# A graph attention layer on one core: stores and reloads between a tile's two transposes, one flipped piece fewer, the kept rows of x read in two parts

**Trace summary.** The page is one execution under the profiler, slowest core; times in us unless marked ns, Lnnn a source line. Parts: engine busy times, 40 slices in busy tenths (PEclk is TensorE's granted clock), DMA queues, the critical chain, the costliest instruction groups (busy, mean ns, idle before and its releaser), DMA issues. The chain is left out here.

```text
span 445.1 us, 9244 instructions
## 1 busy us (share of the span) xinstructions
PE 431.7 (97%) x3772; PEld 388.7 (87%) x3772; DVE 411.6 (92%) x420; ACT 405.9 (91%) x327; POOL 269.7 (61%) x163
## 2 busy tenths in 40 slices
PE   6999999899999999999999999999999999999995
PEld 5888898789999999999999999999999999988884
DVE  4999999999999999999999899999999999999761
ACT  3959989999999999999999999999999999999930
POOL 0000131457777777777777577677776666699860
PEclk9999999999999999999999999999999999999999
DMA  7993789999999999999999999999999999999995
GB/s 239 400 419 130 130 263 299 295 275 286 263 280 264 249 283 271 289 304 270 280 304 275 277 263 258 290 271 277 267 277 285 284 287 275 288 195 198 205 190 138
DMA packets 166650, 117.84 MB, mean 265 GB/s; under 512 B 149840, under 2 KB 162512, under 8 KB 162512
## 3 DMA queue, kind: packets, MB, share of 16 engines
q1 hardware_dynamic: 166064, 117.26, 99.6%
q10 hardware_dynamic: 544, 0.00, 0.1%
HBM read 75.83 MB, written 4.19 MB: 180 GB/s over the span
## 5 line engine op out<-in xcount | busy, mean ns | idle before, releaser
L343 POOL TENSOR_SCALAR dsum<-den,sigma 128x1 f32<-128x1 f32 x32 | 58.7, 1835 | 132.2 <-ACT e L452 132.2
L587 DVE CUSTOM_DVE_ANT_0 e<-mask,nd_row 128x4096 f32<-128x4096 bf16 x30 | 132.7, 4422 | 0.1
L846 PE MATMUL ps<-h_hi,eT 128*128 128x256 f16 x568 | 125.7, 273 | 2.6 <-DMA eT<-rows 2.1
L847 PE MATMUL ps<-h_lo,eT 128*128 128x256 f16 x568 | 125.7, 272 | 0.0
L864 PE MATMUL ps<-h_hi,eT 128*128 128x256 f16 x456 | 124.3, 273 | 0.0
L866 PE MATMUL ps<-h_hi,eT 128*128 128x256 f16 x456 | 124.3, 273 | 0.0
L865 PE MATMUL ps<-h_lo,eT 128*128 128x256 f16 x456 | 124.3, 273 | 0.0
L358 POOL TENSOR_TENSOR rstd<-veps,powers 128x1 f32<-128x1 f32 x32 | 115.3, 3602 | 10.9 <-DVE veps L634 10.6
L452 ACT ACTIVATE e<-e,ebias 128x4096 f32<-128x4096 f32 x32 | 118.8, 3714 | 2.5
L444 ACT ACTIVATE e<-e,s_col 128x4096 f32<-128x4096 f32 x32 | 118.4, 3702 | 0.0
L614 DVE TENSOR_TENSOR rows<-e,rows 128x2048 f16<-128x2048 f32 (+1 forms) x32 | 72.4, 2262 | 1.3 <-ACT rows L470 1.1
(11 more groups left out here) (79 smaller groups left out, 439.3 us busy)
## 6 DMA issues: line engine op xcount, KB each, us to landing
e<-in_adj_dram SPq DMA_DIRECT2D x32, 2048.0 KB, 8.8
eT<-in_x_dram SPq DMA_DIRECT2D x8, 512.0 KB, 8.7
out_dram<-o_sb SPq DMA_DIRECT2D x32, 128.0 KB, 7.8
xr<-in_x_dram SPq DMA_DIRECT2D x24, 128.0 KB, 8.4
eT<-rows SPq DMA_TRANSPOSE x64, 4.9
early<-in_x_dram SPq DMA_DIRECT2D x1, 1024.0 KB, 10.3
early<-in_L_gnn_W_dram SPq DMA_DIRECT2D x1, 256.0 KB, 3.1
ident<-in_identity_dram SPq DMA_DIRECT2D x1, 64.0 KB, 2.9
```

Of the source, the lines that this page charges most:

```text
L587: nc.vector.tensor_tensor_reduce(out=e32[:, t % NS, :], in0=mask[:], in1=nd_row[:], scale=1.0, scalar=3e38, op0=ALU.add, op1=ALU.min, accu ...
L846: nc.tensor.matmul(sums, hiT[:, j, :], h_hi[:, j, :], start=(j == 0), stop=False)
L847: nc.tensor.matmul(sums, hiT[:, j, :], h_lo[:, j, :], start=False, stop=False)
```

**Old kernel.**

| | before |
|---|---|
| time, median of 3 executions (lowest to highest) | 448.56 us (446.95 to 448.88) |
| the profiled execution's own time | 446.85 us |
| its span | 445.1 us |
| TensorE matmuls busy | 431.7 us (97%) |
| VectorE busy | 411.6 us (92%) |
| ScalarE busy | 405.9 us (91%) |
| GpSimd busy | 269.7 us (61%) |
| DMA | 117.84 MB, mean 265 GB/s |

**Computes.**

```python
# x: 4096 x 256 f32, adj: 4096 x 4096 int32 of 0 and 1, W: 256 x 256, a1 and a2: 256
h = x @ W.T
src = h @ a1
dst = h @ a2
e = leaky_relu(src[:, None] + dst[None, :], negative_slope=0.2)
e = where(adj == 0, -9e15, e)
attention = softmax(e, axis=1)
y = x + attention @ h
out = (y - mean(y)) / sqrt(var(y) + 1e-5)      # over the 256 columns of a row
```

**Modification.** A flipped piece is taken from tile 16, so that every tile from 2 to 27 has two. In the SyncE program the store of tile t - 5 and the reload of x for tile t now stand between the hi and the lo transpose of tile t, for all tiles; before, the reload stood ahead of the hi transpose, and the store behind the load of adj (with another order in the last tiles). The 1 MB read of the eight kept tiles of x, which stood behind load 5, becomes two reads of 512 KB: one behind load 3 of adj, ahead of tile 0's transposes, the other in the turn of tile 6. Each has a semaphore of its own.

```diff
     TURNS = [2 if t < 1 or t >= NT - 4 else 0 if t == 1 else 1 for t in range(NT)]
-    FLIPS = [(4, 3 if t in (16,) else 2, 0)[n] for t, n in enumerate(TURNS)]
+    FLIPS = [(4, 2, 0)[n] for t, n in enumerate(TURNS)]
...
-        x_kept_in = sem("x_kept_in")
+        x_kept_in = [sem(f"x_kept_in{part}") for part in range(2)]
 
         def wait_for_x(engine, t):
             if t in KEPT:
-                engine.wait_ge(x_kept_in, 16)
+                engine.wait_ge(x_kept_in[KEPT.index(t) // (len(KEPT) // 2)], 16)
...
+            def keep_x(part):
+                if part:
+                    sp.wait_ge(h_ready, NP)
+                n = len(KEPT) // 2
+                tiles = KEPT[part * n:(part + 1) * n]
+                sp.dma_start(x_kept[:, part * n:(part + 1) * n, :], x_v[:, tiles.start:tiles.stop:tiles.step, :]
+                             ).then_inc(x_kept_in[part], 16)
...
             load(3)
+
+            sp.wait_ge(s_weights_ready, 1)
+            sp.wait_ge(wmag_ready, 1)
+            keep_x(0)
             for t in range(NT):
-                if 2 <= t < NT - 2:
-                    load_x(t)
                 turn_hi(t)
-                if t >= NT - 2:
-                    store(t - 6)
+                if t >= 5:
+                    store(t - 5)
+                if t >= 2:
                     load_x(t)
                 turn_lo(t)
                 if t < NT - NS:
                     load(t + NS)
-                if t == 1:
-                    sp.wait_ge(h_ready, NP)
-                    sp.dma_start(x_kept, x_v[:, KEPT.start:KEPT.stop:KEPT.step, :]).then_inc(x_kept_in, 16)
-                if 5 <= t < NT - 3 or t == NT - 1:
-                    store(t - 5)
+                if t == 6:
+                    keep_x(1)
             for t in range(NT - 5, NT):
                 store(t)
```

**Outcome.** The edit cost 2.6% of the run time.

The changed kernel takes 459.5 us (median of 4 executions, 456.36 to 460.35) against 448.25 us before. The ratio is 1.0256 with a 95% interval of 1.0232 to 1.028: slower, by 11.5 us (from the ratio). The forecast was 447.5 us. An execution that took over 1.5% longer than the fastest of its kernel counts in a median but not in a ratio or its interval, so the two can differ a little.

A forecast was written before the change was run, and what follows sets the result against it. The prediction took TensorE to bound the kernel: 448.56 us, less 0.95 for transposes and 0.4 for tile 2's wait, plus 0.3 for later lo transposes, gave 447.5 us, between 445.6 and 449.6.

The forecast's parts named there:

- That TensorE bounds the kernel and only its work and waits count: From 100 to 400 us TensorE is never idle, so time moves only by work leaving it or by its waits.
- That the new place of store and reload costs 0.3 us: Lo transposes are issued 0.9 us later; slack some 2.8 us at 217 us, less in first tiles, so 0.3 us charged.
- That the eight transposes less at tile 16 give 0.95 us: On TensorE, tile 16 loses one flipped piece, eight transposes at 0.12 us each: 0.95 us less, its matmuls the same.
- That tile 2's wait gets 0.4 us shorter: TensorE's 2.1 us wait at tile 2 shrinks by 0.4 us without the 1 MB of kept x ahead of its transpose.
- The named way to a slower end: Without tile 16's third piece the DMA queue never catches up: lo halves 0.2 us late in 15 tiles, 451 us; slower 0.11.

**Why the prediction was wrong.**

The main cause of the 11.5 us: SyncE's one queue, which carries loads, transposes, reloads and stores in order, lost its lead over TensorE, for the most part because stores and reloads now stand ahead of the load of adj. That new order alone, put into the kernel before, cost 7.2 us. The DMA engines were busy all the time already before (a share of 1.00 to 1.09 in each 50 us from 100 to 400 us); the lead was the time that SyncE spent waiting for ScalarE's hi parts while a load drained. It fell from 120.3 to 40.7 us, a tile's turn of the queue came to 12.63 us, where TensorE needs 12.23 us for a tile, and TensorE's waits for a tile's hi transpose grew from 2.1 to 11.1 us. That it is the queue was shown by giving it room back: with a third flipped piece in three tiles TensorE had 24 transposes more, and yet the kernel fell from 459.5 to 451.0 us, with TensorE's waits for hi transposes at 2.6 us and SyncE's at 115.8 us.

- **That TensorE bounds the kernel and only its work and waits count** held for the kernel before: it was busy for all of the time from 100 to 400 us. What the forecast left out is how near the next limit was. It read the idle times of ScalarE and VectorE, but not the column beside them, the DMA engines' share of 1.05 and 1.09, nor the queue's own waits: 120.3 us in 27 waits, 4.5 us each, all of them behind a load.
- **That the new place of store and reload costs 0.3 us** is the step that failed. Put into the kernel before alone, the new order cost 7.2 us (5.2 to 9.2). The forecast took the 0.9 us by which the lo transpose is issued later, compared it once with the slack of one tile, and found room. But the load of adj stands behind the lo transpose, so it goes out later too, and the next tile's hi transpose stands behind that load in the same queue: the delay can go round from tile to tile. Behind the load, where the copies stood before, SyncE had to wait for ScalarE anyway; at 226.6 us the last copy was issued, and the next transpose could not go before 229.7 us. Ahead of the load there is no such pause. What the copies themselves wait for is not it: SyncE waited 5.3 us before and 1.1 us after for GpSimd's finished rows and sums. That the place against the load matters, and not that the copies part the two transposes, was shown by putting them behind both transposes and ahead of the load: that took 462.5 us, longer than the changed kernel. That the delay is handed on through the load and the next hi transpose is the reading of the queue's timeline that fits this; no run tried it by itself.
- **That the eight transposes less at tile 16 give 0.95 us** was right as work (54.4 to 53.5 us of transposes on TensorE) and wrong as a gain. Taken away alone, the piece made no difference that can be told (0.22%, -0.11% to 0.55%), but nine of ten executions spread from 445.8 to 451.7 us. The piece was the queue's chance to catch up: in the kernel before, the hi transpose's issue grows to 4.99 us by tile 15 and is back at 3.0 us two tiles behind the third piece. In the profiled execution without it, of 450.7 us, the issue grows to 5.7 us by tile 28 and TensorE loses 3.0 us more than before in the last tiles; without it, and with kept x read early in two parts, the issue goes on to 7.2 us by tile 17.
- **That tile 2's wait gets 0.4 us shorter** without the megabyte of kept x behind load 5 came out near: it fell from 2.1 to 1.4 us, and to 1.6 us in the kernel with the old order put back. But the megabyte is not the only way there: with the new order alone, and the megabyte left behind load 5, the wait was 1.6 us too. What was not charged is where half of that megabyte went. With the read in two parts as the only change, the second at tile 6, the kernel took 2.5 us longer (1.5 to 3.4), with 3.0 us of waits between 150 and 225 us. With that second part moved to an earlier place, the old order put back and the third piece gone, the waits between 150 and 225 us were gone as well, but the kernel still took 452.4 us.
- **The named way to a slower end**, that the queue never catches up without the third piece and the end is 451 us (450.5 us by its own terms, 447.5 and 15 times 0.2), had the right place and the wrong weight: it was the new order that took most of the queue's room, the waits were mostly for hi transposes (11.1 us) and not for lo (2.5 us), and the forecast gave all this a chance of 0.11.

The Trainium skill's "DMA: Bandwidth & Descriptors", section "Queues, rings and completion order", says that on each DMA engine the descriptors of one issuing engine's ring are consumed in ring order. The trace agrees: a store of 128 KB landed 7.8 us behind its issue (median) in the kernel before, where most stores stood right behind a load, and 2.4 us in the changed kernel, where they stood ahead of it. In the changed kernel it is the hi transpose that stands behind a load: one issued 0.15 us behind it, at 243.91 us, stood for 8.30 us, and the median issue of all of them was 6.63 us against 2.99 us.

The parts alone (7.2, 2.5 and 1.0 us, the last not clear of noise) come near the whole 11.5 us, but they do not simply add: the last two together, with the order put back, cost 6.0 us. What stays open is why a turn of nearly the same bytes takes longer in the new order: from 100 to 400 us the DMA engines' share is 1.06 in both kernels, and they move 274 GB/s before and 269 GB/s after. Open too is why executions without the third piece differ so much; and why, with it missing, the kernel that reads both parts of kept x early takes 452.4 us when the one with the single read takes 449.3 us. Copies moved to another engine's queue were not tried, so it is not shown how much of the 7.2 us would go with them out of this queue.

**What to carry to other kernels.**

Where one queue carries all transfers of a pipeline, price it like an engine: look at the DMA engines' share, and read the queue's lead from its own waits (here 4.5 us of a turn of 12.07 us). The length of a turn alone does not tell, as a queue with a lead goes at the pace of the engines. In this kernel a small copy was cheap where the queue would wait anyway, and dear ahead of the large transfer that the next tile's transfers stand behind. A delay in such a ring can come back on every turn, so it must not be compared once with the slack of one tile.

**What the hardware showed that was not expected.**

An issue instruction is not always short: transposes of the same size were issued in 1.80 us (at 77.90 us in the kernel before, 12 us behind the last load) and in 8.82 us (at 256.51 us in the changed kernel, 0.1 us behind a load), and SyncE issued nothing else in that time. And the transposes move fewer bytes than loads in the same time. The page's rate over the 40 slices of the changed kernel:

```profile
DMA  8993987999999999999999999999999999999994
GB/s 240 401 423 136 168 276 201 267 278 274 260 307 270 240 245 278 290 276 276 275 269 265 280 247 239 266 266 295 288 265 267 257 286 277 261 213 192 206 193 118
```

With only x and adj coming in, in slices 2 and 3, it is 401 and 423 GB/s; in slices 37 to 39, where the last tiles are turned in full, beside a few small copies, and no load is left, 192 to 206 GB/s with the engines as busy. The Trainium skill's "Advanced Engine Details and Errata", section "X-Bar Transpose (TRN2)", calls transposes as fast as regular transfers; here the measurement says otherwise: within SBUF they moved about half of what the loads from HBM did.
